# Another order of the common step list in a three-stage decoder layer

### Which function is being tuned?

```python
x = _layernorm(x + _L0_attn_ref(x, ...))           # scores q.k + q.rel_k[idx]; output attn.v + attn.rel_v[idx]
x = _layernorm(x + _L0_xattn_ref(x, ctx, ctx, ...)) # causal, q.k / sqrt(8)
x = _layernorm(x + _L0_ffn_ref(x, ...))

# feed-forward, cut
router_probs = softmax(flat @ router_w + router_b)
topk_probs, topk_idx = top_k(router_probs, 2)
shared_out = gelu(flat @ sw1 + sb1) @ sw2 + sb2
expert_out = einsum('teh,ehd->ted', gelu(einsum('td,edh->teh', flat, rw1) + rb1), rw2) + rb2
out = shared_out + einsum('ted,te->td', expert_out, weights)
```

### Which lines change?

Only the text of `SCHEDULE` is another one. The instructions, their operands, the buffers and the rules of who waits for whom are as before; since buffers rotate in the order of the list, which bank a step gets can differ. In the first group `1q` stands ahead of `0bias.0` (before: behind `0p2.7`), `1xT` ahead of `0k`, `0ext` ahead of `0k`, `0ldn.0` (half of the second expert weights) ahead of `1load`, and `0m.0` one score step later. `1st_q` now stands ahead of `0p2.6`, `1k` ahead of `0pv.2`. Farther on, feed-forward steps of one group are woven differently between attention steps of the next. The diff, with the middle of each list left out:

```diff
@@ -74,32 +74,31 @@
 SCHEDULE = """
-0xT 0load 0loadc 0q 1load 0st_q 0k 0wts 0st_k 0cT 0v 0ck 0ext 1xT 0cv 0bias.0 0bias.1 0lrv 0bias.2 0bias.3 0bias.4
-1loadc 0bias.5 0bias.6 0bias.7 0p1.0 0lup.0 0lup.1 0p1.1 0p1.2 0p1.3 0p1.4 0p1.5 0m.0 0ldn.0 0ldn.1 0p1.6 0p1.7
-0p2.0 0m.1 0lsm 0p2.1 0p2.2 0p2.3 0pv.0 0p2.4 0p2.5 0pv.1 0p2.6 0p2.7 1q 0pv.2 0w2.0 1st_q 0st_ck 0pv.3 0w2.1 1k
-0w2.2 1st_k 0pvT.0 0w2.3 0pvT.1 0w2T.0 0w2T.1 2load 0w2T.2 0w2T.3 1bias.0 0XT 0X 1bias.1 2loadc 1bias.2 0o 1bias.3
-1bias.4 1bias.5 1bias.6 0ln 1v 1bias.7 1p1.0 0x1T 1cT 0cq 0st_cq 1p1.1 2xT 2q 1p1.2 1p1.3 0c1.0 0c1.1 0c1.2 0c1.3
-0c1.4 0cm.0 0c1.5 0c1.6 0c1.7 1p1.4 0c2.0 0c2.1 1m.0 0c2.2 0cm.1 1p1.5 0cpv.0 0c2.3 1p2.0 1p1.6 0cpv.1 0c2.4 1p1.7
-0c2.5 0c2.6 1p2.1 1m.1 0cpv.2 0c2.7 1p2.2 0cpvT.0 1pv.0 1p2.3 1p2.4 0cpv.3 1p2.5 1pv.1 1p2.6 1p2.7 2st_q 1cv
-0cpvT.1 1ck 1pv.2 1w2.0 1pv.3 0cX 2k 1w2.1 0cXT 1w2.2 2v 0co 1pvT.0 1w2.3 1pvT.1 0cln 2bias.0 2bias.1 1w2T.0 1st_ck
-1w2T.1 1w2T.2 2bias.2 1w2T.3 0x2T 2st_k 2bias.3 1X 2bias.4 0r 1XT 0up.0 2bias.5 0up.1 1o 0up.2 0g 2bias.6 2bias.7
-0up.3 1ln 2p1.0 2p1.1 1x1T 0dn.0 1cq 3load 0up.4 0up.5 2p1.2 0up.6 0dn.1 2p1.3 1st_cq 2cT 2p1.4 0up.7 0up.8 0dn.2
-0up.9 2m.0 1c1.0 1c1.1 0dn.3 1c1.2 2p2.0 0dn.4 1c1.3 2p1.5 0up.10 0up.11 0up.12 2p2.1 2p2.2 1cm.0 0up.13 1c1.4
-0dn.5 1c1.5 2p1.6 0up.14 0up.15 1c2.0 2p1.7 0dn.6 1c2.1 1c2.2 2m.1 0up.16 1c1.6 1c1.7 0up.17 2p2.3 1c2.3 1cm.1
-1cpv.0 2p2.4 0dn.7 3xT 2p2.5 2p2.6 1cpv.1 2p2.7 0dn.8 1c2.4 1c2.5 3q 2w2.0 1cpvT.0 1c2.6 2pv.0 1c2.7 0fln 1cpv.2
-2pv.1 2w2.1 3st_q 2pvT.0 1cpv.3 2cv 1cX 1cpvT.1 2ck 2w2.2 1cXT 3k 2pv.2 1co 2pv.3 2w2.3 3bias.0 3v 2pvT.1 2w2T.0
-1cln 3bias.1 2w2T.1 2w2T.2 2w2T.3 1x2T 3bias.2 2X 3bias.3 1r 2XT 2st_ck 3st_k 1up.0 1up.1 2o 3bias.4 3bias.5 1g
-1up.2 3bias.6 2ln 3bias.7 1up.3 3p1.0 2x1T 3p1.1 2cq 2st_cq 1up.4 1up.5 3p1.2 3p1.3 1dn.0 1up.6 3p1.4 1dn.1 1dn.2
-1up.7 1up.8 2c1.0 1up.9 3m.0 2c1.1 2c1.2 1dn.3 2c1.3 2c1.4 1up.10 2cm.0 3p1.5 1dn.4 2c1.5 1up.11 2c1.6 1up.12
-3loadc 1up.13 2c1.7 2c2.0 1dn.5 2c2.1 3cT 2cm.1 3p1.6 2c2.2 3ck 2cpv.0 2c2.3 3p1.7 1dn.6 2c2.4 2c2.5 2cpv.1 3p2.0
-2c2.6 2c2.7 3m.1 2cpv.2 2cpvT.0 3p2.1 3p2.2 3p2.3 2cpv.3 3p2.4 3p2.5 3pv.0 2cpvT.1 3pv.1 2cX 1up.14 1up.15 3st_ck
-2cXT 3p2.6 3p2.7 3cv 2co 1up.16 3pv.2 1up.17 3pv.3 3w2.0 2cln 2x2T 3w2.1 2r 3w2.2 3pvT.0 3w2.3 3pvT.1 3w2T.0 3w2T.1
-3w2T.2 3w2T.3 3X 1dn.7 3XT 2up.0 3o 1dn.8 2g 2up.1 2up.2 3ln 1fln 2up.3 3x1T 3cq 2up.4 2dn.0 2dn.1 2up.5 2up.6
-2up.7 2dn.2 2dn.3 3st_cq 3c1.0 3c1.1 2up.8 3c1.2 3c1.3 3c1.4 2up.9 3cm.0 3c1.5 2up.10 3c1.6 2up.11 3c1.7 3c2.0
...
-3loadc 1up.13 2c1.7 2c2.0 1dn.5 2c2.1 3cT 2cm.1 3p1.6 2c2.2 3ck 2cpv.0 2c2.3 3p1.7 1dn.6 2c2.4 2c2.5 2cpv.1 3p2.0
-2c2.6 2c2.7 3m.1 2cpv.2 2cpvT.0 3p2.1 3p2.2 3p2.3 2cpv.3 3p2.4 3p2.5 3pv.0 2cpvT.1 3pv.1 2cX 1up.14 1up.15 3st_ck
-2cXT 3p2.6 3p2.7 3cv 2co 1up.16 3pv.2 1up.17 3pv.3 3w2.0 2cln 2x2T 3w2.1 2r 3w2.2 3pvT.0 3w2.3 3pvT.1 3w2T.0 3w2T.1
-3w2T.2 3w2T.3 3X 1dn.7 3XT 2up.0 3o 1dn.8 2g 2up.1 2up.2 3ln 1fln 2up.3 3x1T 3cq 2up.4 2dn.0 2dn.1 2up.5 2up.6
-2up.7 2dn.2 2dn.3 3st_cq 3c1.0 3c1.1 2up.8 3c1.2 3c1.3 3c1.4 2up.9 3cm.0 3c1.5 2up.10 3c1.6 2up.11 3c1.7 3c2.0
-2dn.4 3c2.1 3cm.1 2dn.5 3c2.2 3c2.3 3cpv.0 3c2.4 3c2.5 3cpv.1 3c2.6 3c2.7 3cpv.2 2up.12 3cX 2up.13 3cpv.3 3cpvT.0
-3cpvT.1 2up.14 2up.15 3cXT 2up.16 3co 2dn.6 3cln 2up.17 2dn.7 3x2T 3r 3up.0 3up.1 3up.2 2dn.8 3up.3 3g 2fln 3up.4
-3up.5 3dn.0 3up.6 3dn.1 3dn.2 3up.7 3up.8 3up.9 3dn.3 3up.10 3dn.4 3up.11 3up.12 3up.13 3dn.5 3dn.6 3up.14 3up.15
-3up.16 3up.17 3dn.7 3dn.8 3fln
+0load 0xT 0ldn.0 1load 0q 0st_q 0ext 1xT 0k 0st_k 0wts 0v 0cT 0ck 1q 0bias.0 0cv 0bias.1 0bias.2 0st_ck 0lrv 0bias.3
+0bias.4 0bias.5 0lup.0 0bias.6 0bias.7 0p1.0 0p1.1 0p1.2 0p1.3 0p1.4 0p1.5 0p1.6 0m.0 0p1.7 0m.1 0p2.0 0loadc 0p2.1
+0p2.2 0p2.3 1loadc 0p2.4 0p2.5 0pv.0 1st_q 0p2.6 0p2.7 0pv.1 1k 0pv.2 0w2.0 0pv.3 0w2.1 0w2.2 0w2.3 0pvT.0 0lup.1
+1st_k 0pvT.1 0w2T.0 0w2T.1 0w2T.2 0w2T.3 0X 1bias.0 1bias.1 1v 0XT 1bias.2 1bias.3 0o 1bias.4 1bias.5 1bias.6 0ln
+2load 1bias.7 1p1.0 1p1.1 0x1T 1cT 0cq 1p1.2 1p1.3 2xT 1p1.4 0st_cq 2k 0c1.0 0c1.1 0c1.2 0c1.3 0c1.4 0cm.0 0c1.5 0c1.6
+0c1.7 1p1.5 0ldn.1 0c2.0 0c2.1 0lsm 0c2.2 0cm.1 1m.0 1p1.6 0c2.3 0cpv.0 2q 0c2.4 1p1.7 0cpv.1 0c2.5 0c2.6 1p2.0 0c2.7
+1m.1 0cpv.2 1p2.1 0cpvT.0 2st_q 1p2.2 1p2.3 1cv 0cpv.3 1p2.4 2st_k 1p2.5 1pv.0 0cpvT.1 1p2.6 1p2.7 0cX 1pv.1 1ck 1pv.2
+1pv.3 0cXT 1w2.0 1w2.1 1pvT.0 0co 1st_ck 0cln 1w2.2 1w2.3 2bias.0 1pvT.1 1w2T.0 1w2T.1 1w2T.2 2bias.1 3load 1w2T.3
+0x2T 2bias.2 2bias.3 1X 2v 0r 1XT 2bias.4 2bias.5 0up.0 1o 2bias.6 0up.1 2bias.7 0up.2 0g 1ln 0up.3 2p1.0 2loadc 0dn.0
+1x1T 2p1.1 0up.4 1cq 0up.5 0dn.1 2p1.2 0dn.2 0up.6 0up.7 2p1.3 0up.8 0up.9 2p1.4 0up.10 0up.11 2p1.5 1st_cq 1c1.0 2m.0
+0dn.3 1c1.1 0up.12 3xT 1c1.2 0up.13 0dn.4 1c1.3 2p2.0 0dn.5 2p2.1 0dn.6 0up.14 1cm.0 1c1.4 1c1.5 0up.15 0up.16 0up.17
+2p2.2 1c1.6 1c1.7 1c2.0 1c2.1 1cm.1 2cT 2p1.6 1c2.2 3q 1c2.3 2p1.7 1cpv.0 0dn.7 1c2.4 1cpv.1 1c2.5 2m.1 3k 1c2.6 0dn.8
+1cpv.2 1c2.7 1cpvT.0 2p2.3 2p2.4 2pv.0 2p2.5 1cpv.3 2p2.6 2p2.7 2pv.1 1cX 1cpvT.1 2pv.2 3v 3st_q 0fln 3st_k 3loadc
+2pv.3 2pvT.0 2w2.0 2w2.1 1cXT 2w2.2 1co 2w2.3 2ck 2pvT.1 2w2T.0 3bias.0 3bias.1 2w2T.1 1cln 2w2T.2 2cv 2w2T.3 1x2T
+3bias.2 2st_ck 2X 3bias.3 1r 3bias.4 2XT 1up.0 2o 1up.1 3bias.5 1g 3bias.6 1up.2 1up.3 2ln 3bias.7 3p1.0 2x1T 2cq
+1dn.0 2st_cq 3p1.1 1up.4 3p1.2 1dn.1 1up.5 3p1.3 1up.6 1dn.2 1up.7 2c1.0 2c1.1 1up.8 2c1.2 2c1.3 3cT 2c1.4 1up.9 2cm.0
+2c1.5 1dn.3 2c1.6 3p1.4 1up.10 2c2.0 1dn.4 2c1.7 2c2.1 1up.11 2cm.1 3p1.5 1up.12 1up.13 2c2.2 3m.0 3p1.6 2cpv.0 2c2.3
+3p1.7 2c2.4 2cpv.1 2c2.5 3m.1 3ck 1dn.5 2c2.6 2cpv.2 2c2.7 3p2.0 2cpvT.0 3p2.1 3p2.2 2cpv.3 3p2.3 3p2.4 3pv.0 3p2.5
+2cpvT.1 3p2.6 3pv.1 3p2.7 3st_ck 2cX 1dn.6 3cv 2cXT 1up.14 2co 1up.15 3w2.0 1up.16 1up.17 2cln 3w2.1 2x2T 3pv.2 2r
+3pv.3 3w2.2 3w2.3 3pvT.0 3pvT.1 3w2T.0 3w2T.1 3w2T.2 3w2T.3 3X 1dn.7 3XT 2g 3o 1dn.8 2up.0 3ln 2up.1 1fln 2up.2 3x1T
+2up.3 3cq 2up.4 3st_cq 2dn.0 2dn.1 2up.5 2up.6 2up.7 2dn.2 2dn.3 2up.8 3c1.0 3c1.1 2up.9 3c1.2 3c1.3 2up.10 3c1.4
...
+2c1.5 1dn.3 2c1.6 3p1.4 1up.10 2c2.0 1dn.4 2c1.7 2c2.1 1up.11 2cm.1 3p1.5 1up.12 1up.13 2c2.2 3m.0 3p1.6 2cpv.0 2c2.3
+3p1.7 2c2.4 2cpv.1 2c2.5 3m.1 3ck 1dn.5 2c2.6 2cpv.2 2c2.7 3p2.0 2cpvT.0 3p2.1 3p2.2 2cpv.3 3p2.3 3p2.4 3pv.0 3p2.5
+2cpvT.1 3p2.6 3pv.1 3p2.7 3st_ck 2cX 1dn.6 3cv 2cXT 1up.14 2co 1up.15 3w2.0 1up.16 1up.17 2cln 3w2.1 2x2T 3pv.2 2r
+3pv.3 3w2.2 3w2.3 3pvT.0 3pvT.1 3w2T.0 3w2T.1 3w2T.2 3w2T.3 3X 1dn.7 3XT 2g 3o 1dn.8 2up.0 3ln 2up.1 1fln 2up.2 3x1T
+2up.3 3cq 2up.4 3st_cq 2dn.0 2dn.1 2up.5 2up.6 2up.7 2dn.2 2dn.3 2up.8 3c1.0 3c1.1 2up.9 3c1.2 3c1.3 2up.10 3c1.4
+2up.11 3cm.0 3c1.5 3c1.6 2dn.4 2up.12 3c1.7 3c2.0 3c2.1 3cm.1 2dn.5 3c2.2 3c2.3 3cpv.0 3c2.4 3c2.5 3cpv.1 3c2.6 3c2.7
+3cX 3cpvT.0 3cpv.2 2up.13 3cpv.3 3cpvT.1 2dn.6 3cXT 2up.14 3co 2up.15 3cln 2up.16 2dn.7 2up.17 3x2T 3r 3up.0 2dn.8
+3up.1 3up.2 3up.3 3g 3up.4 3up.5 2fln 3up.6 3dn.0 3dn.1 3up.7 3dn.2 3up.8 3up.9 3dn.3 3up.10 3up.11 3up.12 3up.13
+3dn.4 3dn.5 3dn.6 3up.14 3up.15 3up.16 3up.17 3dn.7 3dn.8 3fln
 """
```

### What did one profiled run look like?

One profiled execution on the slowest core, in us unless ns is written; L12 is line 12 of the kernel. 1 busy time (PEld: TensorE's weight loads), 2 busy tenths in 40 slices (PEclk: granted clock), 3 DMA queues, 4 the chain that ended last, 5 costly groups with the idle time before them and its releaser, 6 DMA issues.

```text
span 436.2 us, 11109 instructions
## 1 busy us (share of the span) xinstructions
PE 373.2 (86%) x4653; PEld 277.8 (64%) x4665; DVE 303.7 (70%) x632; ACT 226.6 (52%) x317; POOL 79.9 (18%) x92
## 2 busy tenths in 40 slices
PE   4584387766779999999999999998999989799992
PEld 2373146634556887868787877785686757566862
DVE  7519964388987678999946889978757586056334
ACT  3470174730258694457886843177974316744340
POOL 8920000120231002001340020034011103411001
PEclk9965589986989999999999999999999999999997
DMA  3645325532001430400015502103100400000000
GB/s 94 197 124 157 100 29 158 160 111 59 7 3 53 149 98 5 130 3 4 7 39 170 148 17 95 29 5 86 29 3 2 128 6 6 2 0 2 26 0 24
DMA packets 30988, 26.86 MB, mean 62 GB/s; under 512 B 12706, under 2 KB 30043, under 8 KB 30171
## 3 DMA queue, kind: packets, MB, share of 16 engines
q1 hardware_dynamic: 27610, 25.86, 21.5%
q10 hardware_dynamic: 3136, 0.27, 0.5%
q0 software_dynamic: 192, 0.03, 0.0%
HBM read 18.38 MB, written 7.35 MB: 59 GB/s over the span
## 4 chain that ended last, share of the span: by engine, by line
PE 57%; DVE 18%; DMA 9%; ACT 6%; issue 4%; SPq 3%; POOL 1%; POOLq 0%; DVEq 0%; ACTq 0%
PE ps_f L758 12%; PE ps_f L747 12%; PE ps_s L577 9%; PE ps_f L605 4%; DMA parts_by_head<-part 3%; PE ps_s L570 3%; DVE ST L1013 3%; PE ps_f L556 3%; PE ps_s L669 3%; DVE ST L982 3%; DVE MX L985 2%; PE ps_f L614 2%; DVE MX L989 2%; PE ps_f L545 2%; DMA QS<-parts_by_head 2%
## 5 line engine op out<-in xcount | busy, mean ns | idle before, releaser
L577 PE MATMUL ps_s<-QS,KS 125*128 125x128 bf16 (+1 forms) x768 | 78.5, 247 | 12.1 <-DVE ST L982 7.0
L577 PEld LDWEIGHTS ps_s<-QS,KS 125*128 125x128 bf16 (+1 forms) x768 | 63.6, 105 | 35.5 <-issue 11.0
L881 ACT ACTIVATE HT<-ps_f,hb 128x512 f32<-128x512 f32 x72 | 48.6, 688 | 65.2 <-PE ps_f L747 45.7
L758 PEld LDWEIGHTS ps_f<-w,HT 128*128 128x128 f32 x576 | 68.8, 192 | 7.0 <-issue 4.6
L758 PE MATMUL ps_f<-w,HT 128*128 128x128 f32 x576 | 71.8, 276 | 0.1
L747 PE MATMUL ps_f<-x2T,w 128*128 128x512 f32 x144 | 70.6, 601 | 0.0
L518 POOL TENSOR_SCALAR_AFFINE_SELECT PC<-PC 128x1024 f32<-128x1024 f32 x32 | 34.7, 1092 | 152.6 <-ACT PC L843 152.6
L836 ACT ACTIVATE ST<-ST 128x1024 f32<-128x1024 f32 x32 | 33.4, 1056 | 36.8 <-DVE ST L1013 36.2
L1099 DVE SCALAR_TENSOR_TENSOR acc<-ps_f,gw,acc 128x128 f32<-128x128 f32 x128 | 35.6, 340 | 20.2 <-PE ps_f L758 19.6
L843 ACT ACTIVATE PC<-ps_s 128x1024 f32<-128x1024 f32 x32 | 32.4, 1025 | 30.5 <-PE ps_s L577 26.5
L982 DVE TENSOR_TENSOR ST<-ps_s,ST 128x1024 f32<-128x1024 f32 x32 | 38.5, 1204 | 13.9 <-PE ps_s L577 13.8
(11 more groups left out here) (119 smaller groups left out, 498.8 us busy)
## 6 DMA issues: line engine op xcount, KB each, us to landing
parts_by_head<-part SPq DMA_DIRECT2D x16, 384.0 KB, 2.7
QS<-parts_by_head SPq DMA_DIRECT2D x24, 256.0 KB, 3.8
KS<-parts_by_head SPq DMA_DIRECT2D x24, 256.0 KB, 4.4
w<-in_L_ffn_rw SPq DMA_DIRECT2D x4, 512.0 KB
xin<-in_x SPq DMA_DIRECT2D x16, 64.0 KB, 2.4
cin<-in_ctx SPq DMA_DIRECT2D x4, 256.0 KB, 4.4
out_x<-acc SPq DMA_DIRECT2D x16, 64.0 KB, 1.8
RV<-rel_v_by_distance SPq DMA_DIRECT2D x1, 512.0 KB, 4.4
```

What stands on the lines that cost most here:

```text
L577: last = nc.tensor.matmul(ps[:, o:o + S], KS[a][0:kd, c:c + S], queries(a, kd, h, j), start=not masked and j == 0, stop=j == NB - 1, skip_ ...
L758: last = nc.tensor.matmul(ps[:, b * E:(b + 1) * E], HT[n % 2][:, f, b * S:(b + 1) * S], w2[:, e, f, :], start=f == 0, stop=f == NF - 1 and ...
L881: nc.scalar.activation(HT[n % 2][:, f, :], ps[:, :], ACT.Gelu, bias=hb[:, e, f:f + 1]).then_inc(ht_ready, 1)
```

### How fast was the old version?

| what | value |
|---|---|
| median of 3 runs | 437.05 us (436.19 to 439.19) |
| span of the profiled execution | 436.2 us |
| TensorE matmul busy | 373.2 us (86%), 4653 instructions |
| VectorE busy | 303.7 us (70%) |
| ScalarE busy | 226.6 us (52%) |
| GpSimd busy | 79.9 us (18%) |
| mean granted TensorE clock | 0.942 |

### What was expected?

No single engine was taken to bound the whole span; TensorE is almost always busy from about 127 us. 437.0 us less 5.5 gained, plus 2.0 for query splitting and 0.5 for contention, gave 434.0 us, range 429.5 to 439.5.

### Did it help?

The edit cost 2.8% of the run time.

The changed kernel takes 450.03 us (median of 4 runs, 449.66 to 450.16), the kernel before 436.77 us on the same chip (436.19 to 439.19). The ratio is 1.028 with a 95% interval of 1.0243 to 1.0318: slower by about 12 us. The forecast was 434.0 us, with a range up to 439.5.

What follows compares the result with a forecast made beforehand.

Steps and rivals of the forecast that it cites:

- everything behind the first cross scores: TensorE almost always busy from about 127 us, so reordering returns little; rewoven feed-forward steps at the end counted as nothing.
- early weight load: Half load of the expert weights, moved ahead of the second x load: may hold that load back a little; no separate charge.
- way to slower: Weight load and external table's writes delay first scores by 3 us more, busy VectorE swallows later savings: about 439.5 us.
- charge for splitting the second group's queries ahead of the first bias: ScalarE and VectorE split those queries before copying the first group's bias, which its scores await: about 2.0 us lost.
- Time saved or lost early: TensorE must work off everything left, so idle time saved early moves the end almost one for one.
- two operand waits of the second group: TensorE's waits before the second group's bias matmuls (2.10 us) and scores (1.85 us) should vanish: 3.95 us gained.
- first wait: TensorE's 2.10 us before the second group's bias matmuls, put down to an operand transfer; should vanish.
- third wait: TensorE's 5.18 us before the first cross scores, put down to second-group operand transfers; a fifth score step fills about 1.5 us.
- chain of cross queries: Steps leading to the first cross scores; said to start perhaps 1.5 us sooner.
- Moving the first group's first shift step behind one more score step: In the first group's scores: said to be about even, with no gain or loss counted.

### Why was the prediction wrong?

The kernel was forecast at 434.0 us, at most 439.5, and took 450.03 us, 12 to 13 us more than before. No single step makes that. The main cause is that the new weaving makes TensorE's work take longer over the whole span, mostly by small idle times, also in the two thirds where it looks full. This was shown by keeping the order before for longer and longer and following the changed order from there on: with the order before kept to the second group's bias (76 us) the kernel took 1.0227 times the time of before, kept to the third group's scores (166 us) 1.0145, kept to the fourth group's (253 us) 1.0052, against 1.028 with none of it. That is 2.3, 3.6, 4.1 and 2.3 us for the four stretches, each give or take 1 to 3 us; half of the loss, 6.3 us, lies behind 166 us.

- **The step that failed most: everything behind the first cross scores (101 us) was counted as nothing,** because little is idle there. That TensorE is busy is true (87.28 of 88 us from 166 to 254 us), but it says only that nothing is to be gained. A list of steps that keeps an engine 99% busy can lose when its order changes: the same steps between the third and the fourth group's first scores took 87.5 us in the order before and 92.5 us in the changed one, 92.0 to 92.5 us in all eight traces with that part of the changed order. TensorE was idle 0.7 us of them before and 2.9 us after, and busy 86.8 us before and 89.6 us after with the same matmuls at the same granted clock, 1.00. What the trace shows behind 166 us are waits of mostly 0.2 to 0.9 us. One larger one can be read off near the end: between the fourth group's last two value steps the order before has two feed-forward steps (four matmuls, 1.98 us), the changed one has only one of them, and the last value step then waits for GpSimd's masking. That wait before, and after (timeline of TensorE):

```profile
378.76 1.07 PE L605 MATMUL ps_f<-PC,VA 128*18 128x128 f32 x32 [0.53 <-POOL PC L518]
```

```profile
389.82 1.07 PE L604 MATMUL ps_f<-PC,VA 128*18 128x128 f32 x32 [1.67 <-POOL PC L517]
```

- **The early weight load, said to hold the x load back "a little", and the order of keys and second x transposes, not priced at all.** With the 512 KB ahead of it in the queue the second x load came only at 17.46 us, and the first group's keys had been put behind the transposes that need it. TensorE waited 7.27 us, and the first scores started 6.7 us late instead of the 2.0 us forecast. With the weight load alone taken back the x load came 2.7 us sooner and the kernel took 448.2 us; with the keys alone put back in front, the first scores came 3.35 us sooner and it took 446.45 us. The prediction's way to slower was near it, with transfers that delay the first scores by 3 us, but not with keys that stand behind a load they do not need; it was held for unlikely.
- **The charge for splitting the second group's queries ahead of the first bias, 2.0 us, was right in kind and a little high.** With the keys in front, and these queries and the early weight load still ahead, the first scores started 3.3 us later than before. In that trace the split itself took 2.1 us and pushed the first bias copy back by 1.4 us; the other 2.0 us came with the weight load: behind it the stacking of the first group's own queries was issued at 18.1 us, with the weight load taken back at 15.9 us, as before.
- **Time saved or lost early was said to move the end almost one for one; for the first scores it did not.** With the whole order before kept to 76 us they started 6.3 us sooner than in the changed kernel, and the end came 2.3 us sooner.
- **The two operand waits of the second group, 3.95 us, did go,** and the delay fell from 6.7 us at the first group's scores to 2.4 us at the second's, 4.3 us given back; in the five other kernels with these steps in the changed order it was 2.4 to 4.4 us. This part of the sum held, about in size. Two remarks belong to it. The first wait, 2.10 us, stands in the trace as "issue" and not as a transfer; the stacking of these queries was issued up to 72.1 us and landed 3.5 to 3.9 us later, which fits the 75.97 us at which it ended. And a new wait of 1.77 us, likewise "issue", came up at 76.69 us after the change, in the middle of one run of short matmuls.
- **The third wait, 5.18 us, was said to lose 1.5 us, and its chain of cross queries to start 1.5 us sooner; together they lost time.** The wait belongs to the first group's cross queries, not to the second group. In the changed order their projection stands behind a second score step, which takes VectorE 2.4 us. The wait shrank by 1.0 (to 4.17 us), but with a fifth score step moved in front of it, TensorE met a new wait of 3.09 us for VectorE just ahead. From the second group's first score step to the first cross scores it took 14.0 us before and 15.6 us after, and with the order before kept to 76 us still 15.7 us. The prediction had seen that VectorE was busy 12.00 of 15 us there, and used it only for its way to slower.
- **Moving the first group's first shift step behind one more score step was about even,** as forecast: counted from the first score step, the first of the eight shifted score steps came 1.8 us later than before, the eighth at the same time (31.0 us before, 30.9 us after).
- **Not foreseen: a hole of 3.33 us in the middle of four transposes at 148 us.** Its releaser is given as "issue". The changed order stacks the third group's queries and keys back to back, and from 140.5 to 148.9 us no 16 KB block of the instruction queue came through, where before there were two. With the stacking of the keys alone moved back the hole was 0.31 us and the kernel took 447.52 us (ratio 1.0245 instead of 1.028). Splitting the burst of 128 short matmuls ahead of it did not help (450.07 us). The Trainium skill, page "Runtime: NRT & Kernel Launch", section "Instruction fetch mechanics", says that instructions come in 16 KiB blocks over a DMA queue of the sequencer's own, and that this is mostly hidden; the trace agrees on the size, and the hole is a case in which it was not hidden. Its page "DMA: Bandwidth & Descriptors", section "Queues, rings and completion order", says that a DMA engine takes turns between queues a whole packet at a time, which fits a block that waits behind large stackings; which engine carried the block, the runs here do not show.

What stays open: the 6.3 us behind 166 us are located, not taken apart. The traces show the small waits, but no run put single ones of them back. Nor is it known why TensorE was busy 2.9 us longer between the third and the fourth group's scores; some matmul records are missing from the trace of before (1157 of 1168 in this stretch), but busy and idle time together were only 87.5 us there.

### What carries over to other kernels?

When a change reorders a list that all engines share, price every stretch, the full ones too: a stretch in which the bound engine is 99% busy has nothing to win, but it can lose 5 of 92 us without a single conspicuous wait. Where two orders hold the same steps between two marks, compare the lengths of these stretches; here that was sharper than the total times. Read a load's price by when it lands, not by when it is issued: a large early load on the same queue ate four microseconds of earlier issue. And for each pair that changes places, ask which step now stands behind a transfer that it does not need.

### What was not expected of the hardware?

- Two stackings of 768 KB each, issued within 4 us, held back the 16 KB block of instructions with whose arrival TensorE went on after 3.33 us idle; with one of them there, the idle time was 0.31 us. In the waits this shows only as "issue" between two instructions of one step, with no semaphore involved.
- The issue of the second x load itself took longer behind the weight load: 3.70 us for its four pieces, against 2.17 us before and 1.93 us with the weight load taken back.
